# One wide bf16 eviction per head in attention, and GpSimd for a third of the second normalisation

### What is the reference?

```python
x = x + attn(layernorm(x), ...)       # x: (8, 2048, 2048)
x = x + ffn(layernorm(x), ...)

# attn: 16 query heads, 4 key/value heads, head dimension 128
scores = einsum('btkgd,bskd->bkgts', qg, k) * 128 ** -0.5
scores = scores + tril(ones((T, T)))  # adds 1, hides nothing
p = softmax(scores)
out = einsum('bkgts,bskd->btkgd', p, v) @ wo.T + bo
# ffn
h = gelu(x @ proj1.T + proj1_bias)    # 2048 -> 8192
out = h @ proj2 + proj2_bias          # 8192 -> 2048
```

### What was edited?

In attention the transposes of a unit become 16 transposing instructions that write bf16 into one PSUM tensor `ps_t` of 128x2048, which is copied by one instruction. There is one such tensor in place of three float32 buffers of 128x512, so the transposes of a unit wait for the copy of the unit before. The product with the values gets a second PSUM tensor and waits for the eviction of two products earlier. In the second normalisation, blocks 2, 5, 8, 11 and 14 move from VectorE to GpSimd, with a temporary of their own.

```diff
-                ps_t3 = [esC.enter_context(
-                    nc.psum_tensor(f"ps_t3_{i}", [128, WBC], F32))
-                    for i in range(3)]
-                pvps = esC.enter_context(
-                    nc.psum_tensor("pvps", [128, G * 128], F32))
+                ps_t = esC.enter_context(nc.psum_tensor("ps_t", [128, T], BF16))
+                pvps = [esC.enter_context(
+                    nc.psum_tensor(f"pvps{i}", [128, G * 128], F32))
+                    for i in range(2)]
...
                             p.w(t, "s_dve_p", up + 1)
-                            for w in range(NW):
-                                uwg = NW * up + w
-                                p.w(t, "s_dve_ev", uwg - 2)
-                                for jj in range(WBC // 128):
-                                    j = w * (WBC // 128) + jj
-                                    ins = t.matmul(
-                                        ps_t3[uwg % 3][:, jj * 128:(jj + 1) * 128],
-                                        p_sb[up % 3]()[:, j * 128:(j + 1) * 128],
-                                        ident[:], start=True, stop=True)
-                                p.inc(ins, "s_pe_tr")
+                            p.w(t, "s_dve_ev", up)
+                            for j in range(NT):
+                                ins = t.transpose(
+                                    ps_t[:, j * 128:(j + 1) * 128],
+                                    p_sb[up % 3]()[:, j * 128:(j + 1) * 128],
+                                    ident[:])
+                            p.inc(ins, "s_pe_tr")
...
-                            p.w(t, "s_dve_ev", NW * (4 * kvi + 4))
-                            p.w(t, "s_act_af", kvi)
+                            p.w(t, "s_dve_ev", 4 * kvi + 4)
+                            p.w(t, "s_act_af", kvi - 1)
...
-                            for w in range(NW):
-                                uwg = NW * ue + w
-                                p.w(v, "s_pe_tr", uwg + 1)
-                                if g == 0 and w == 0:
-                                    p.w(v, "s_pe_pv", kvi - 1)
-                                p.inc(v.tensor_copy(
-                                    pTg_of(kvi % 2, g)[:, w * WBC:(w + 1) * WBC],
-                                    ps_t3[uwg % 3][:]), "s_dve_ev")
+                            p.w(v, "s_pe_tr", ue + 1)
+                            if g == 0:
+                                p.w(v, "s_pe_pv", kvi - 1)
+                            p.inc(v.tensor_copy(pTg_of(kvi % 2, g)[:], ps_t[:]),
+                                  "s_dve_ev")
...
                             for c in range(NCC):
+                                if c % 3 == 2:
+                                    continue
...
+                        def phE2_g3(g):
+                            p.w(g, "s_dve", e2mark[0])
+                            for c in range(NCC):
+                                if c % 3 != 2:
+                                    continue
+                                cs = slice(c * TH, (c + 1) * TH)
+                                p.w(g, "s_pool", p.cnt["s_pool"])
+                                p.inc(g.tensor_mul(t33[:], xn2[:, cs], ab2[:]),
+                                      "s_pool")
+                                p.w(g, "s_pool", p.cnt["s_pool"])
+                                p.inc(g.tensor_add(xn2[:, cs], t33[:], bma2[:]),
+                                      "s_pool")
+                        block.gpsimd(phE2_g3)
```

More of the change, by code:

```diff
@@ L441, in build_nc @@
                     for i in range(2)]
-                WBC = min(512, NT * 128)
-                NW = (NT * 128) // WBC
-                NW_C = NW
-                ps_t3 = [esC.enter_context(
-                    nc.psum_tensor(f"ps_t3_{i}", [128, WBC], F32))
-                    for i in range(3)]
-                pvps = esC.enter_context(
-                    nc.psum_tensor("pvps", [128, G * 128], F32))
+                ps_t = esC.enter_context(nc.psum_tensor("ps_t", [128, T], BF16))
+                pvps = [esC.enter_context(
+                    nc.psum_tensor(f"pvps{i}", [128, G * 128], F32))
+                    for i in range(2)]
                 bC = dict(p.cnt)
@@ L509, in phC_pe @@
                                     ins = t.matmul(
-                                        pvps[:, g * 128:(g + 1) * 128],
+                                        pvps[kvi % 2][:, g * 128:(g + 1) * 128],
                                         lv,
@@ L523, in emit_af @@
                         :, kv2 * G:(kv2 + 1) * G, tt2 * 128:(tt2 + 1) * 128]
-                    src = pvps[:].rearrange("p (g t) -> p g t", t=128)
+                    src = pvps[kvi % 2][:].rearrange("p (g t) -> p g t", t=128)
                     p.inc(s.activation(dst, src, AF.Identity, bias=f32(0.0)),
@@ L537, in phC_act @@
                                 p.w(s, "s_dve_p", u - 1)
-                                p.w(s, "s_pe_tr", NW * (u - 2))
+                                p.w(s, "s_pe_tr", u - 2)
                             last = None
@@ L645, in phD_pe @@
                 def phD_pe(t):
-                    p.w(t, "s_dve_ev", NW_C * NU)
+                    p.w(t, "s_dve_ev", NU)
                     p.w(t, "s_act_af", NKV)
@@ L704, in build_nc @@
                 t32 = Em("t32", [128, TH], BF16)
+                t33 = Em("t33", [128, TH], BF16)
                 ab2 = Em("ab2", [128, TH], BF16)
@@ L810, in build_nc @@
                         block.scalar(phE2_s2)
+                        e2mark = [0]
                         def phE2_v3(v):
@@ L816, in phE2_v3 @@
                                 op0=ALU.mult, op1=ALU.mult), "s_dve")
+                            e2mark[0] = p.cnt["s_dve"]
                             for c in range(NCC):
+                                if c % 3 == 2:
+                                    continue
                                 cs = slice(c * TH, (c + 1) * TH)
@@ L933, in phE4_pe @@
                         def phE4_pe(t, bE4=bE4):
+                            p.w(t, "s_pool", bE4["s_pool"])
                             for hb in range(NHB):
```

### Where does the old version spend its time?

One profiled execution on the slowest core, in us unless ns is written; L12 is line 12 of the kernel. 1 busy time (PEld: TensorE's weight loads), 2 busy tenths in 40 slices (PEclk: granted clock), 3 DMA queues, 4 the chain that ended last, 5 costly groups with the idle time before them and its releaser, 6 DMA issues.

```text
span 4015.5 us, 54247 instructions; the slowest of 8 cores (4008.0 to 4015.5 us)
## 1 busy us (share of the span) xinstructions
PE 3270.3 (81%) x19893; PEld 1750.8 (44%) x20240; DVE 1748.5 (44%) x3197; ACT 1001.9 (25%) x1828; POOL 33.8 (1%) x64
## 2 busy tenths in 40 slices
PE   3499966666666666669968999999992999999999
PEld 1144445555555555554423444444440444444444
DVE  2412277777777777773232222223133122222313
ACT  3034444444444444441131000010102101000010
POOL 0000000000000000000000000000000000000000
PEclk8799988888888888889989999999996999999999
DMA  5123200000000000005626666666674655555556
GB/s 191 42 63 76 72 1 1 1 1 1 1 1 1 1 1 2 1 1 148 192 80 133 151 151 152 150 152 148 156 206 111 154 150 149 155 148 153 151 155 191
DMA packets 620081, 381.26 MB, mean 95 GB/s; under 512 B 7089, under 2 KB 605489, under 8 KB 615730
## 3 DMA queue, kind: packets, MB, share of 16 engines
q1 hardware_dynamic: 611762, 344.23, 34.5%
q0 software_dynamic: 8064, 33.56, 2.4%
HBM read 352.60 MB, written 25.17 MB: 94 GB/s over the span
## 4 chain that ended last, share of the span: by engine, by line
PE 66%; DVE 15%; issue 8%; DMA 5%; ACT 5%; DVEq 1%; ACTq 0%; SPq 0%; POOLq 0%
PE pso L963 21%; PE psh L943 20%; DVE xn L568 8%; PE pvps L509 8%; PE psqk L384 7%; PE pso L653 5%; ACT xn L546 3%; DMA p1stg<-p1T 2%; PE psvt L333 1%; PE ps_t L495 1%; DVE xn L580 1%; PE sc L482 1%; DMA xstg<-xT 1%; DVE Zp L577 1%; DMA xn<-r1T 1%
## 5 line engine op out<-in xcount | busy, mean ns | idle before, releaser
L943 PE MATMUL psh<-qbuf,p1bf 128*128 128x512 bf16 x4014 | 885.5, 380 | 82.5 <-DVE p1bf L886 78.1
L963 PE MATMUL pso<-qbuf,p2bf 128*128 128x512 bf16 x4014 | 880.9, 379 | 16.2 <-ACT qbuf L979 11.9
L546 ACT ACTIVATE xn<-sc 128x896 bf16<-128x896 f32 (+7 forms) x736 | 553.9, 768 | 703.4 <-PE sc L482 703.4
L568 DVE CAST xn<-ps_t 128x512 bf16<-128x512 f32 x1024 | 634.2, 681 | 175.6 <-PE ps_t L495 175.6
L495 PE MATMUL ps_t<-ident_s,xn 128*128 128x128 bf16 x4096 | 366.8, 236 | 421.1 <-DVE xn L568 413.8
L943 PEld LDWEIGHTS psh<-qbuf,p1bf 128*128 128x128 bf16 x4096 | 401.3, 98 | 565.8 <-issue 85.7
L963 PEld LDWEIGHTS pso<-qbuf,p2bf 128*128 128x128 bf16 x4096 | 400.0, 98 | 497.1 <-issue 15.4
L495 PEld LDWEIGHTS ps_t<-ident_s,xn 128*128 128x128 bf16 x4096 | 289.8, 106 | 546.4 <-issue 495.9
L979 ACT ACTIVATE qbuf<-psh,b1f 128x1024 bf16<-128x1024 f32 x128 | 142.5, 1113 | 1402.1 <-PE psh L943 1402.1
L886 DVE CAST p1bf<-p1stg 128x2048 bf16<-128x2048 f32 x128 | 156.9, 1227 | 701.2 <-PE psh L943 483.2
L920 DVE CAST p2bf<-p2stg 128x2048 bf16<-128x2048 f32 x128 | 157.0, 1227 | 613.3 <-PE pso L963 527.0
(11 more groups left out here) (86 smaller groups left out, 1177.9 us busy)
## 6 DMA issues: line engine op xcount, KB each, us to landing
p1stg<-p1T SPq DMA_DIRECT2D x128, 1024.0 KB, 9.5
p2stg<-p2T SPq DMA_DIRECT2D x128, 1024.0 KB, 7.8
wstg<-wqT SPq DMA_DIRECT2D x16, 1024.0 KB, 8.6
wstg<-woT SPq DMA_DIRECT2D x16, 1024.0 KB, 12.6
xblk<-xT SPq DMA_DIRECT2D x16, 1024.0 KB, 8.5
xstg<-xT SPq DMA_DIRECT2D x8, 1024.0 KB, 5.9
xstg<-xT POOLq DMA_DIRECT2D x8, 1024.0 KB, 6.0
r1T<-r1b POOLq DMA_DIRECT2D x16, 512.0 KB, 9.8
```

Source lines behind the costliest of these rows:

```text
L546: last = s.activation(p_sb[u % 3]()[:, il:ih], sc[sh][:, il - h0:ih - h0], AF.Exp, bias=f32(bias), scale=f32(D ** -0.5), accum_out=acc)
L568: p.inc(v.tensor_copy(pTg_of(kvi % 2, g)[:, w * WBC:(w + 1) * WBC], ps_t3[uwg % 3][:]), "s_dve_ev")
L943: ins = t.matmul(psh[hc % 2][:, sl], p1bf[hc % 2][:, c * 128:(c + 1) * 128], xn2[:, c * TH + ns * SWT: c * TH + (ns + 1) * SWT], start=(c ...
L963: ins = t.matmul(pso2[i % 2][:, sl], p2bf[i % 2][:, hc * 128:(hc + 1) * 128], hblk[:, hc * TH + ns * SWT: hc * TH + (ns + 1) * SWT], start ...
```

### How long did it take before?

| what | before |
|---|---|
| time, median of 3 runs | 4019.84 us |
| the profiled execution: its time, its span | 4017.06 us, 4015.5 us |
| TensorE busy, whole span | 3270.3 us (81%) |
| VectorE busy, whole span | 1748.5 us (44%) |
| ScalarE busy, whole span | 1001.9 us (25%) |
| start of the first and of the last copy out of ps_t (L568) | 517.4 us, 1820.8 us |
| TensorE busy in attention: scores L482, transposes L495, values L509 | 265.8, 366.8, 315.9 us |
| busy from 640 to 960 us: PE, VectorE, ScalarE (of 320) | 211.81, 249.02, 149.01 us |
| granted TensorE clock in that window | 0.86 |

### Faster or slower?

Change in run time: -9.5%.

The changed kernel takes 3637.97 us (median of 10 runs) against 4018.54 us before: the ratio is 0.9052, with a 95% interval of 0.9042 to 0.9062. That is 380.6 us less; 245 were forecast. In some executions the cores of one die or both show a lower granted clock and take longer; ratios and intervals leave these out. The profiled execution has a span of 3635.7 us, against 4015.5 us before.

A forecast was written before the change was run, and what follows sets the result against it. VectorE was taken to bound attention (about 1,303 us): 64 groups lose 3.9 us each, 250 us, and the normalisation adds 5, so 245 us less than before. Forecast 3,775 us, 8 times in 10 between 3,715 and 3,900.

The forecast's parts named there:

- The main cause: Attention, VectorE's copies out of PSUM: 2.48 us a unit falls to 1.23 us, if bf16 in PSUM reaches two columns a cycle.
- A unit of about 3.15 us: Attention: a unit without a value product falls from 4.39 us to about 3.15 us, copy to copy.
- one buffer costs little: Attention: transposes, 1.4 us a unit, run while VectorE sums and scales, some 1.9 us, and end before the copy.
- VectorE still idles about 3.2 us a group: Attention, value product's turn: it starts about a microsecond earlier, but VectorE returns earlier too; idle was 3.18 us.
- The allowance from 15.8 to 16.5 us a group: Attention: a group sums to 15.8 us; with TensorE busy 14.8 us in it, 16.5 was allowed.
- The clock as a danger: Attention: TensorE's clock falls to 1.2 GHz, a group's 14.8 us become 25.5, the time about 4,345 us; chance 4%.
- The normalisation, +5 us in a range of -5 to +30: Second normalisation, two halves: VectorE keeps 17.5 of 25 us a half; GpSimd's ten operations take 22 us, perhaps 40.
- The second value tensor moves nothing: Attention, value products: a second PSUM tensor changes no time, since that eviction is waited for nowhere.

### Why the prediction had the direction and the mechanism right, and the size too small

In attention a unit is one head with 128 query rows. VectorE copies the transposed probabilities of one unit out of PSUM, then sums and scales those of a later unit; after every fourth unit, a group, TensorE multiplies the four with the values (the value product, 64 matmuls).

**The main cause, as forecast.** The kernel got 380.6 us faster because VectorE bounds attention and its copies out of PSUM take half the time: 1.22 us a unit where 2.48 us were spent. A unit shrank from 4.39 to 3.13 us, which over 256 units is 323 of the 402 us that attention became shorter. The changed kernel with every unit copied twice took 3887.36 us, 249.4 us more, although nothing else was undone. The kernel before with only the transposes' results turned to bf16, in the old four batches, took 3760.82 us, 257 us less than before. The Trainium skill, "VectorE: DVE Perf Modes", section "Why PSUM operands drop a tier", says that a PSUM operand allows at most two elements a cycle in 16 bits and one in float32. The trace agrees: 2,048 columns in 1.22 us against 2.48 us.

**A unit of about 3.15 us: right.** It measured 3.13 us. The claim that one buffer costs little held too: the 16 transposes take 1.05 us beside VectorE's sums. The value product then starts 0.87 us before the copy, where it had started 1.20 us after it; that is 2.07 us earlier, and about a microsecond was forecast.

**VectorE still idles about 3.2 us a group: wrong, and the step that failed.** Around the value product VectorE waits for the next transposes, and the prediction kept that wait at the 3.18 us of one group before. It measured 1.50 us (96.0 us over 64 groups). The step took the value product at the 5.24 us it had before. There it ran mostly at TensorE's lower clock, to which TensorE had fallen after it waited over 2 us a turn for VectorE. With shorter turns the clock stays at 1.00 (0.87 before) and the product takes 3.74 us, which is 1.5 of the 1.7 us by which the step was off. The rest of the step came out nearly even, as forecast: the product starts 2.07 us earlier against the copy, but VectorE comes back 1.26 us earlier and 0.66 us more lie between the product's end and the next copy, together 0.15 us less waiting.

That the waiting lowers the clock was shown in the kernel before: with 768 score matmuls added where TensorE had waited, its clock rose from 0.87 to 1.00, VectorE's idle time fell from 175.6 to 97.9 us, and the kernel with more work took 3944.11 us, 74 us less. The clock had not fallen in every group, so the group that was read was a dear one: over 64 groups before, VectorE idled 2.74 us and the product took 4.94 us in the mean. By these means the wait became 1.24 us shorter and the product 1.16.

**The allowance from 15.8 to 16.5 us a group: wrong, mostly for the same reason.** It rested on TensorE being busy 14.8 us a group, also read at the mixed clock. After the change TensorE's scores, transposes and value products are busy (293.5 + 270.9 + 241.5) / 64 = 12.6 us, and a group takes 14.09 us, little more than its units and its waiting (4 x 3.13 + 1.50 = 14.02). In the kernel before with the added score matmuls, at a clock of 1.00, the transposes took 314.7 us in place of 366.8 and the value products 241.5 in place of 315.9: most of the fall is the clock, and the transposes' last step to 270.9 us came with the change itself. The two steps together are 64 x 2.4 = 154 us, and attention became 402 us shorter where 250 were forecast.

**The clock as a danger: it ran the other way.** The prediction gave 4% to a clock that falls and a time of 4,345 us. It had the right coupling, but looked only at what the new instructions might do to the clock, not at what faster copies do to TensorE's waiting. The Trainium skill, "TensorE: Matmul & The Clock Gate", Part 4, says that transposing instructions don't count as busy for the clock in the same way. No run here shows that: with the same transposing instructions the clock was at 1.00 in the changed kernel, 0.94 with each unit copied twice, and 0.63 with a copy of 9.26 us. With each unit copied twice and 768 score matmuls added it was back at 1.00. What moved it was how long TensorE waited for VectorE.

**The normalisation, +5 us in a range of -5 to +30: right within its range.** It costs 18.8 us: with it back on VectorE alone the changed kernel took 3619.16 us. GpSimd's ten operations of about 2.4 us are 24 us a half, near the lower of the two figures forecast (22 and 40 us); that is partly luck, since the 22 came from a conversion of 128 columns with one input. VectorE's part did not stay at 17.5 us: in the first half its eleven pairs lasted 34.7 us (1699.97 to 1734.62 us), and all sixteen pairs on VectorE alone 25.4 us (1699.08 to 1724.44 us). Two such differences are 18.6 us. The timeline of the changed kernel at the start of the first normalisation:

```profile
1699.97 0.69 DVE L816 TENSOR_TENSOR t<-qbuf,ab 128x1024 bf16<-128x1024 bf16 x1
1700.08 2.56 POOL L830 TENSOR_TENSOR t<-qbuf,ab 128x1024 bf16<-128x1024 bf16 x1 [38.36 <-DVE bma L807]
1700.77 2.42 DVE L819 TENSOR_TENSOR qbuf<-t,bma 128x1024 bf16<-128x1024 bf16 x1
1702.78 2.38 POOL L833 TENSOR_TENSOR qbuf<-t,bma 128x1024 bf16<-128x1024 bf16 x1
1703.29 2.42 DVE L816 TENSOR_TENSOR t<-qbuf,ab 128x1024 bf16<-128x1024 bf16 x1
```

VectorE's first operation, begun before GpSimd's, takes 0.69 us. The next ten, beside GpSimd, take 2.42 us each, and those shown end 0.55 us after one of GpSimd's; the eleven behind them, when GpSimd is done, take 0.69 us again. Whether GpSimd is held up too is not shown, because no run has it working alone. The Trainium skill, "GPSIMD Engine Reference", section "1. Specifications", says that GpSimd shares its SBUF interfaces with VectorE and contends with VectorE instructions that have two SBUF inputs; these have two, and the trace agrees.

**The second value tensor moves nothing: not tried alone.** In neither trace does TensorE wait for that eviction.

**What stays argued.** The changed kernel with the normalisation on VectorE is 142 us faster than the kernel with bf16 and four batches. The difference lies in attention (1042.6 us from the first copy to the last, against 901.5). Less copying (66 us), less waiting around the value product (48 us) and less waiting for ScalarE (20 us) are read from rows and make 134 us; no run split the wide copy from the single buffer or from the second value tensor.

### What carries over to other kernels?

Where VectorE copies transposes out of PSUM and bounds the stage, let them land in PSUM as bf16. One wide copy in place of four went with a further gain here, but was not tried alone. Before adding up the time after a change, look at the granted clock of the rows that the sum uses: durations read while TensorE waits for another engine can be those of its lower clock, and they shrink when that engine gets faster. Moving a share of two-input elementwise work from VectorE to GpSimd can make VectorE's share slower (2.42 us an operation in place of 0.69); price it with both running.

### What did the runs show that was not expected?

More TensorE work made the kernel before faster, 3944.11 against 4018.25 us, because it kept the clock up.

A bf16 copy from PSUM to SBUF of 2,048 columns took 9.26 us with both sides in steps of 128 columns, and 1.22 us with neighbours adjacent: 7.6 times as long, where twice had been estimated.

Beside GpSimd, a two-input operation of VectorE on 128x1024 bf16 took 2.42 us and not 0.69: eleven pairs of them beside GpSimd's five took 34.7 us, and sixteen alone 25.4 us.
